# Relative attention with experts: order of the first-pass jobs, place of the turned maxima, shape of the corner products, unrolled loops

## What was changed

Only `attention` changes. First-pass jobs of chunks 1 to 3: 28 plain jobs first, and then the jobs that need the relative part, each followed by a share of the remaining plain ones. In a step that has an "r" job, the places are chosen so that both score pairs and the value product stand between the closing job and "r". The corners: `side` is loaded three times, on partitions 0 to 95; VectorE turns it in blocks of 32 into `corner`; GpSimd splits that into three bf16 parts `cparts`; and TensorE multiplies them with `pick`, a bf16 selection matrix, in one product over all 128 output partitions. The hardware loops become Python loops.

```diff
+MIX = 28
-        side = sb("side", [P, 2, HG * TPC, HP], F32)
+        side = sb("side", [HP * PARTS, 2, HG * TPC, HP], F32)
+        corner = sb("corner", [HP * PARTS, 2, HG * TPC, HP], F32)
+        cparts = sb("cparts", [HP * PARTS, 2, 2, HG * TPC, HP], BF16)
+        pick = sb("pick", [HP * PARTS, 2, P], BF16)
...
         def first_pass(qc, far):
             jobs = [("m", qc, kc, h, TPC * qc + i) for kc in far + [qc] for h in range(HG) for i in range(TPC)]
-            last = lambda j: qc == 0 and j[2] == QC - 1
-            return sorted(jobs, key=lambda j: last(j) * 4 + (j[2] == qc) * 2 + (row_pieces(j[2], j[4])[1] is not None))
+            if qc == 0:
+                last = lambda j: j[2] == QC - 1
+                return sorted(jobs, key=lambda j: last(j) * 4 + (j[2] == qc) * 2 + (row_pieces(j[2], j[4])[1] is not None))
+            reach = [j for j in jobs if row_pieces(j[2], j[4])[1] is not None]
+            plain = [j for j in jobs if row_pieces(j[2], j[4])[1] is None]
+            mixed, free = plain[:MIX], plain[MIX:]
+            for i, job in enumerate(reach):
+                mixed += [job] + free[i * len(free) // len(reach):(i + 1) * len(free) // len(reach)]
+            return mixed
...
-                sp.dma_start(side[0:HP, i, :, :],
-                             bass.AP(edge.tensor, edge.offset, [[SIDE, HP], [P * SIDE, HG * TPC], [1, HP]])).then_inc(s_side[i], 16)
-                sp.dma_start(side[P - HP:P, i, :, :],
-                             bass.AP(skew.tensor, o + (P - HP) * PITCH + P, [[PITCH, HP], [SPAN, HG * TPC], [1, HP]])
-                             ).then_inc(s_side[i], 16)
+                if last or qc:
+                    hold(s_corner, val(go, QC, qc))
+                for j in range(PARTS):
+                    sp.dma_start(side[HP * j:HP * j + HP, 0, :, :],
+                                 bass.AP(edge.tensor, edge.offset, [[SIDE, HP], [P * SIDE, HG * TPC], [1, HP]])).then_inc(s_side, 16)
+                    sp.dma_start(side[HP * j:HP * j + HP, 1, :, :],
+                                 bass.AP(skew.tensor, o + (P - HP) * PITCH + P, [[PITCH, HP], [SPAN, HG * TPC], [1, HP]])
+                                 ).then_inc(s_side, 16)
...
-                for h in (2 * pair, 2 * pair + 1):
-                    for qt, rows, place, pick in ((kt + 1, P - HP, 0, 0), (kt - 1, 0, P - HP, P - HP)):
-                        if TPC * qc <= qt < TPC * (qc + 1):
-                            place += P * qt - CH * qc
-                            mm = pe.matmul(st[rows:rows + HP, h, place:place + HP], side[:, qc % 2, TPC * h + qt - TPC * qc, :],
-                                           ident[:, pick:pick + HP], start=False, stop=True, skip_group_check=True,
-                                           tile_position=(0, rows))
+                for edge, qt in enumerate((kt + 1, kt - 1)):
+                    if TPC * qc <= qt < TPC * (qc + 1):
+                        place = P * qt - CH * qc + edge * (P - HP)
+                        for h in (2 * pair, 2 * pair + 1):
+                            mm = pe.matmul(st[:, h, place:place + HP], pick[:, edge, :],
+                                           cparts[:, qc % 2, edge, TPC * h + qt - TPC * qc, :],
+                                           start=False, stop=True, skip_group_check=True)
...
+            def places_of(mine):
+                kinds = [job[0] for _, _, job in mine]
+                if "r" not in kinds:
+                    return (1, 2, 4)
+                end = kinds.index("r")
+                begin = max([k + 1 for k, (_, _, job) in enumerate(mine) if job in CLOSING and k < end], default=min(1, end))
+                return (begin, max(begin, end - 1), end)
...
-                    places = (0, 0, 0) if i == 0 else (1, 2, 4)
+                    places = (0, 0, 0) if i == 0 else places_of(mine)
...
-            with pe.Fori(0, B * NG - 1) as g:
-                chunk((g, 0), 1, PLAN_C1)
+            for g in range(B * NG - 1):
+                chunk((0, g), 1, PLAN_C1)
...
+            def split_corners(go, qc):
+                done = [val(go, 4 * QC, 4 * qc + i + 1) for i in range(4)]
+                parts = cparts[:, qc % 2, :, :, :]
+                pool.wait_ge(s_corner, val(go, QC, qc + 1))
+                pool.tensor_copy(parts, corner[:, :, :, :]).then_inc(s_split, 1)
...
+                pool.tensor_tensor(corner[0:2 * HP, :, :, :], corner[0:2 * HP, :, :, :], parts[0:2 * HP], ALU.subtract
+                                   ).then_inc(s_split, 1)
...
+                pool.tensor_copy(parts[0:2 * HP], corner[0:2 * HP, :, :, :]).then_inc(s_split, 1)
...
+                rows = slice(HP, 2 * HP)
+                pool.tensor_tensor(parts[rows], corner[rows, :, :, :], parts[rows], ALU.subtract).then_inc(s_split, 1)
...
-            def chunk(go, qc):
+            def chunk(go, qc, following):
                 take_off(go, qc)
                 for i in range(QT):
                     if QT * qc + i in BAND:
                         band(go, QT * qc + i)
+                    if i == 11 and following:
+                        split_corners(*following)
...
+            def turn_corners(go, qc):
+                dve.wait_ge(s_side, val(go, SIDES * QC, SIDES * (qc + 1)))
+                wait(dve, s_split, val(go, 4 * QC, 4 * qc))
+                dve.transpose(corner[:, :, :, :].rearrange("p e x q -> p (e x q)"),
+                              side[:, :, :, :].rearrange("p e x k -> p (e x k)")).then_inc(s_corner, 1)
...
                     if job == NEXT[qc]:
+                        turn_corners(go, qc)
                         dve.wait_ge(s_near[qc % 2], val(go, 16 * QC, 32 * (qc // 2 + 1)))
```

More of the change, by code:

```diff
@@ L480, in attention @@
         s_near = [sem(f"near_loaded{i}") for i in range(2)]
-        s_side = [sem(f"side_loaded{i}") for i in range(2)]
+        s_side, s_corner, s_split, s_pick = sem("side_loaded"), sem("corner_turned"), sem("corner_split"), sem("pick_ready")
+        SIDES = 16 * 2 * PARTS
         s_wrote = [sem(f"rows_written{i}") for i in range(2)]
@@ L700, in store @@
             def store(go):
-                sp.wait_ge(s_taken, val(go, NJ, NJ + (AT_B + JB.index(JWT[-1]) + 1 if go[1] == 0 else AT_A + len(JWT))))
+                sp.wait_ge(s_taken, val(go, NJ, NJ + (AT_B + JB.index(JWT[-1]) + 1 if sum(go) < B * NG - 1 else AT_A + len(JWT))))
                 dst = (t["att"][go[1]] if isinstance(go[0], int) else
@@ L715, in _ @@
             send_rows(0)
[L716 to L728, removed]
+            for g in range(B * NG - 1):
+                rows((0, g), 1)
+                load_near((0, g), 2, ((0, g), 1))
+                load_q((0, g + 1), 0, 1, s_q)
+                rows((0, g), 2)
+                load_near((0, g), 3, ((0, g), 2))
+                load_ahead((0, g + 1), (0, g))
+                rows((0, g), 3)
+                load_first((0, g + 1), (0, g))
+                rows((0, g + 1), 0)
+                load_near((0, g + 1), 1, ((0, g), 4))
+                load_rest((0, g + 1), (0, g))
+                store((0, g))
             last = (0, B * NG - 1)
@@ L763, in run_job @@
                     ahead = go
-                    if job == r0[0] and not isinstance(go[0], int):
+                    if job == r0[0] and sum(go) < B * NG - 1:
                         loaded, ahead = s_q, (go[0], go[1] + 1)
@@ L819, in second @@
                     pe.wait_ge(s_row, val(go, NROW * QC, NROW * (qc + 1)))
-                    pe.wait_ge(s_side[qc % 2], val(go, 16 * QC, 32 * (qc // 2 + 1)))
+                    pe.wait_ge(s_split, val(go, 4 * QC, 4 * (qc + 1)))
                 own = TPC * qc <= kt < TPC * (qc + 1)
@@ L866, in chunk @@
                     prev = lambda: values(*((go, n - 1) if n else ((go[0], go[1] - 1), STEPS - 1)))
-                    if n == 0 and isinstance(go[0], int):
+                    if n == 0 and sum(go) == 0:
                         prev = lambda: None
                     done = 0
-                    places = (0, 0, 0) if i == 0 else (1, 2, 4)
+                    places = (0, 0, 0) if i == 0 else places_of(mine)
                     for act, k in zip((lambda: second(go, n, 0), lambda: second(go, n, 1), prev), places):
@@ L888, in _ @@
                 run_job((0, 0), job, NR0 + i)
-            pe.wait_ge(s_ones, 7)
+            pe.wait_ge(s_ones, 5)
+            pe.wait_ge(s_pick, 1 + 2 * PARTS)
             chunk((0, 0), 0, PLAN_B0)
-            with pe.Fori(0, B * NG - 1) as g:
-                chunk((g, 0), 1, PLAN_C1)
-                chunk((g, 0), 2, PLAN_C2)
-                chunk((g, 0), 3, PLAN_A)
-                chunk((g, 1), 0, PLAN_B)
+            for g in range(B * NG - 1):
+                chunk((0, g), 1, PLAN_C1)
+                chunk((0, g), 2, PLAN_C2)
+                chunk((0, g), 3, PLAN_A)
+                chunk((0, g + 1), 0, PLAN_B)
             last = (0, B * NG - 1)
@@ L963, in _ @@
                     pool.sem_inc(s_seen, 1)
```

(52 more changed lines are left out.)

## The program it belongs to

```python
q, k, v = proj(Wq, bq), proj(Wk, bk), proj(Wv, bv)      # [B, H, S, HD]
idx = jnp.clip(pos[None, :] - pos[:, None], -20, 20) + 20
attn1 = jnp.einsum('bhqd,bhkd->bhqk', q, k)
attn2 = jnp.einsum('bhqd,qkd->bhqk', q, rel_k[idx])
attn = jax.nn.softmax((attn1 + attn2) / scale, axis=-1)
w1 = jnp.einsum('bhqk,bhkd->bhqd', attn, v)
w2 = jnp.einsum('bhqk,qkd->bhqd', attn, rel_v[idx])
x = (w1 + w2).transpose(0, 2, 1, 3).reshape(B, S, E)
x = layernorm(hidden + x @ Wo.T + bo)
```

## Baseline

| | before |
|---|---|
| measured time, median of 3 (lowest to highest) | 2780.17 us (2777.75 to 2781.43) |
| the profiled execution: its own time / its span | 2780.79 us / 2778.7 us |
| instructions | 55011 |
| TensorE busy, share of the span | 2477.2 us, 89% |
| VectorE | 1797.3 us, 65% |
| ScalarE | 1319.8 us, 47% |
| GpSimd | 486.4 us, 18% |
| mean granted TensorE clock | 0.954 of full speed |

### Profiler output for the unedited kernel

The page is one execution under the profiler, slowest core; times in us unless marked ns, Lnnn a source line. Parts: engine busy times, 40 slices in busy tenths (PEclk is TensorE's granted clock), DMA queues, the critical chain, the costliest instruction groups (busy, mean ns, idle before and its releaser), DMA issues. The chain is left out here.

```text
span 2778.7 us, 55011 instructions
## 1 busy us (share of the span) xinstructions
PE 2477.2 (89%) x17240; PEld 1152.2 (41%) x17240; DVE 1797.3 (65%) x4873; ACT 1319.8 (47%) x1541; POOL 486.4 (18%) x892
## 2 busy tenths in 40 slices
PE   4838999999999999999999999899999669989998
PEld 2412333433433343343334334333433346656666
DVE  3848887877777777777877777887786142432123
ACT  2512655455456545555654555565456422342222
POOL 1550211111122112111211121112122120001000
PEclk8966999999999999999999999999999879999999
DMA  4883223333422342442233234333321240001000
GB/s 159 273 235 88 59 63 79 79 79 85 85 64 66 77 81 52 99 91 68 65 81 78 53 69 106 78 69 76 82 51 44 50 132 16 8 23 61 8 8 16
DMA packets 391606, 212.23 MB, mean 76 GB/s; under 512 B 179319, under 2 KB 380539, under 8 KB 391291
## 3 DMA queue, kind: packets, MB, share of 16 engines
q1 hardware_dynamic: 299930, 167.31, 25.4%
q10 hardware_dynamic: 91360, 41.05, 5.6%
HBM read 124.83 MB, written 83.02 MB: 75 GB/s over the span
## 5 line engine op out<-in xcount | busy, mean ns | idle before, releaser
L1034 DVE TENSOR_REDUCE mx<-sc_ps 128x1 f32<-128x512 f32 (+5 forms) x2368 | 1260.1, 570 | 397.1 <-PE sc_ps L810 380.9
L937 ACT ACTIVATE pr<-st_ps 128x1024 f32<-128x1024 f32 x1024 | 1003.7, 1022 | 801.8 <-PE st_ps L830 453.6
L810 PE MATMUL sc_ps<-ks,qs 96*128 96x512 bf16 (+3 forms) x2432 | 718.8, 361 | 58.7 <-DVE on L1069 17.1
L830 PE MATMUL st_ps<-qs,ks 99*128 99x512 bf16 (+3 forms) x2304 | 621.3, 350 | 26.4 <-issue 18.2
L856 PE MATMUL o_ps<-pr,vs 128*32 128x512 f32 (+4 forms) x5120 | 557.5, 525 | 0.4 <-ACT pr L937 0.4
L986 POOL COPY pw<-pr 32x128 f32<-32x128 f32 (+3 forms) x752 | 230.0, 306 | 1259.4 <-ACT pr L937 1163.9
L810 PEld LDWEIGHTS sc_ps<-ks,qs 96*128 96x128 bf16 x2432 | 195.6, 98 | 571.9 <-DVE mx L1034 222.3
L830 PEld LDWEIGHTS st_ps<-qs,ks 99*128 99x128 bf16 x2304 | 215.4, 100 | 222.3 <-ACT pr L937 69.4
L1423 PE MATMUL hp_ps<-x1t,w1s 128*128 128x512 f32 x512 | 231.0, 604 | 21.6 <-ACT hid L1499 17.5
L1499 ACT ACTIVATE hid<-hp_ps,b1s 128x512 f32<-128x512 f32 x128 | 86.1, 686 | 273.9 <-PE hp_ps L1423 273.7
L1437 PE MATMUL op_ps<-w2s,hid 128*128 128x256 f32 x960 | 212.7, 383 | 0.0
(11 more groups left out here) (148 smaller groups left out, 1363.3 us busy)
## 6 DMA issues: line engine op xcount, KB each, us to landing
near<-skewed_rows SPq DMA_DIRECT2D x32, 1280.0 KB, 7.5
skewed_rows<-band_rows ACTq DMA_DIRECT2D x98, 220.5 KB, 2.8
skewed_rows<-band_rows ACTq DMA_DIRECT2D x117, 147.0 KB, 2.1
k_parts<-parts SPq DMA_DIRECT2D x64, 192.0 KB, 3.4
qs<-q_parts SPq DMA_DIRECT2D x192, 64.0 KB, 2.4
ks<-k_parts SPq DMA_DIRECT2D x144, 64.0 KB, 2.3
ks<-k_parts SPq DMA_DIRECT2D x48, 192.0 KB, 6.6
v_ones<-vst SPq DMA_DIRECT2D x64, 136.0 KB, 2.2
```

The source lines that it names most:

```text
L810: mm = pe.matmul(bank[:, a - lo:e - lo], qs[0:KR, qc, h, q0:q0 + P], ks[0:KR, kind, h, a:e], start=(i == 0), stop=True, skip_group_check=True)
L830: mm = pe.matmul(st[:, h, a - CH * qc:e - CH * qc], ks[:, kind, h, P * kt:P * kt + P], qs[:, qc, h, a - CH * qc:e - CH * qc], start=(i == ...
L937: act.activation(pr[:, n % PRB, 2 * pair:2 * pair + 2, :], st[:, 2 * pair:2 * pair + 2, :], ACT.Exp).then_inc(s_exp, 1)
L1034: ins = dve.tensor_reduce(mx[:, row, place:place + 1], bank[:, a:e], AX.X, ALU.max)
```

## Forecast, written ahead of the run

The prediction took TensorE to bound attention, busy 224 of 240 us. Its terms, -37 - 17 - 55 + 12 + 16, summed to -81 us, so 2700 us, range 2655 to 2760 us.

## On the chip

Run time went down by 0.9%.

The kernel with the change takes 2754.31 us (median of 4 runs, 2753.67 to 2754.96), the kernel before, run beside it, 2779.10 us: a ratio of 0.991 with a 95% interval of 0.9893 to 0.9927. It is 25 us faster, where 80 us were forecast.

The account below looks back on a forecast made before the run.

Parts of the forecast that it names:

- GpSimd's splits "fit its idle time": In attention, GpSimd's splitting of the corners was claimed to fit that engine's idle time; no figure in the sum.
- Turned maxima behind value products: In attention, TensorE's 42.5 us wait for the split maxima nearly all covered by two score products and a value group: -37 us.
- Loops: At each turn of attention's loop, TensorE's idling on "issue" (14.8 us in six waits) goes, for seven turns: -17 us.
- Corners: In attention's corner products, one bf16 record replaces two f32 records at the same 58 ns each: about -55 us of TensorE.
- VectorE's transposes: In attention, 32 added transposes cost VectorE about 45 us, a quarter reaching TensorE through the three-bank ring: +12 us.
- late side loads: In two tight chunks of four, loads expected 16 to 18 us after the start, needed at about 15 us: +16 us.
- The rival way: Each added side-load pair costs 4.4 + 0.5 us of issue; +128 instead of +16 us, near 2810 us; no separate chance given.

## Afterwards

### Why the prediction fell short

The direction was right and 2754 us lies in the range of 2655 to 2760 us, but the gain was 25 us and not 80. The step that failed is the one sentence that GpSimd's splits "fit its idle time": it put them at nothing in the sum, without a row for it. That the time still lies in the range is luck, since no term and no rival of the prediction spoke of this: with the splits begun two steps earlier the kernel gains 104 us, more than the sum, and the splits where they stood take 79 us of them back.

**The main cause: GpSimd's splitting of the corners blocks VectorE's splitting of the maxima, and TensorE waits for that.** GpSimd had idle time, but the four splits (1.0, 2.1, 1.0 and 2.1 us) were put where VectorE runs a chain of small operations that TensorE waits for. Each operation of the chain that met a GpSimd instruction, but for the reduce at its head, was held until this ended, so that 175 ns became 367 to 739 ns on the mean and up to 2.05 us. TensorE's wait for the chain rose from 42.5 to 57.4 us, and after the wait the granted clock fell, in chunk 0 of all seven groups of the stretch (0.95 on the mean; before it was 1.00). Beginning the same splits two steps earlier, with nothing else changed, brought the time to 2675 us: the collision costs 79 us. Of these 39 are the wait itself (57.4 to 18.7 us), and most of the rest is the clock, by an estimate: the length of each chunk times what its granted clock lacks of 1.00, over 29 chunks of attention in the profiled executions, comes to 48 us in the changed kernel and 3 us with the splits earlier. With the old order and the old places the same two steps are worth 85 us (2797 to 2712 us).

The Trainium skill, "SBUF — State Buffer", section "Who interferes with whom", says that VectorE's casts and copies in a two-port mode and GpSimd lock each other out for a whole instruction, that a VectorE operation with two SBUF inputs contends with a GpSimd instruction that reads SBUF, and that a `tensor_reduce` never does. This trace agrees: the two casts and the two subtractions were held to within 0.04 us of GpSimd's end, and the reduce ahead of them took 253 ns in both kernels.

The terms of the sum:

- **Turned maxima behind value products, -37 us forecast.** The mechanism holds: with the splits two steps earlier, the kernel takes 2710 us with the old places and 2675 us with the new ones, 35 us less, and 18.7 us of the wait are left. In the changed kernel the held chain had become longer than what stands between closing job and turning, and the wait came out 15 us above that of the kernel before. The new order and places helped there too: without them, with loops and corners alone, the wait was 82.9 us and the time 2797 us, 42 us above the changed kernel's.
- **Loops, -17 us forecast.** With the loops alone unrolled the kernel gains 45 us. The forecast counted the waits (14.8 us in six turns, taken for seven) and left out the clock, which was below 1.00 in five of the six chunks that follow a turn: one of them took 59.5 us at a mean clock of 0.97 and takes 54.8 us at 1.00 unrolled. These chunks bring 29 of the 45 us. Another 17 us come from chunks 2 and 3 of the groups, which hold no turn; their cause stays open.
- **Corners, -55 us forecast for TensorE.** The records halved, but one costs 82 ns and not 58: -32 us. That the f32 and the bf16 product take the same time each was an assumption. Net of VectorE's transposes the corners bring about 20 us (2734 us with the loops alone, 2712 us with loops and corners) when their splits begin two steps earlier.
- **VectorE's transposes, +12 us, and late side loads, +16 us forecast.** The transposes took some 40 us of VectorE, 32 at 1236 ns each and not 1400; how much of it reached TensorE was not measured apart. The loads were in time in every chunk but the first group's first, where VectorE waited 9.0 us and attention's first score product came 7 us later (250.3 to 257.4 us). The rival way, in which each pair of loads takes 4.9 us to issue, did not come: five of six issue in about half a microsecond, now and then one in up to 2.0 us.

Set in a row, the runs take the gain apart: loops -45 us, corners with the earlier splits about -20, mixed order nothing that can be measured, new places -35, together the -104 us of the kernel at 2675 us. They add up because each is the difference of two neighbouring kernels; what the new places do with the old order of the jobs was not tried. With the splits at their step in the changed kernel, 79 us are lost again, and the 25 us are what is left. How the mixed order alone would do with the collision was not tried either.

### What to carry to other kernels

Idle time of an engine is not free room: look at what the other engines do in the very stretch where the new work lands, and keep long GpSimd instructions away from a chain of small VectorE operations that TensorE waits for. Price a wait of TensorE by the length of the stretch that follows it and its granted clock, not by the idle time alone. The collision cost 79 us for 39 us of waits, and the chunks after the loop's turns 29 us for 15 us: about twice what the table of waits shows. But the new places gave only 35 us for 31 us of waits, so two is no fixed factor. When two changes are made at once, one that would gain can hide behind one that loses; here moving one call by two steps was worth three times the change.

### What the hardware showed that had not been expected

- A VectorE operation on 16 elements per partition, 175 ns alone, took 2.05 us when it began while a GpSimd subtraction of 32x1024 ran, and ended 0.04 us after it.
- A bf16 product of 96x32 with 128 output partitions cost 82 ns of TensorE, more than the 58 ns of each of the two records of an f32 product with 32 output partitions.
- A turn of the hardware loop idled TensorE for about 2.5 us (14.8 us in six), and one chunk after it took 4.8 us longer than unrolled.
